# Projections unrolled, with the next batch's turns and the first group's row maxima among their units

**Trace summary.** The page is one execution under the profiler, slowest core; times in us unless marked ns, Lnnn a source line. Parts: engine busy times, 40 slices in busy tenths (PEclk is TensorE's granted clock), DMA queues, the critical chain, the costliest instruction groups (busy, mean ns, idle before and its releaser), DMA issues. The chain is left out here.

```text
span 3092.6 us, 45090 instructions
## 1 busy us (share of the span) xinstructions
PE 2872.8 (93%) x16692; PEld 2043.1 (66%) x16692; DVE 1510.6 (49%) x3062; ACT 1044.2 (34%) x1443; POOL 1383.4 (45%) x701
## 2 busy tenths in 40 slices
PE   3999999989998999699999999999999959999997
PEld 1888778878887888455555555555555537777775
DVE  4212222131113111276666666666666536778785
ACT  1222221121222111055555555555555521121121
POOL 2322232241224122167777777776777722344342
PEclk7999999999998999799999999999999979999998
DMA  7444333233333444644444555544444253544541
GB/s 236 163 163 160 145 136 136 109 128 144 122 126 112 174 172 167 159 103 114 111 111 111 119 121 124 121 118 110 114 110 111 63 168 105 153 124 127 160 122 55
DMA packets 153889, 404.22 MB, mean 131 GB/s; under 512 B 21756, under 2 KB 57012, under 8 KB 152712
## 3 DMA queue, kind: packets, MB, share of 16 engines
q1 hardware_dynamic: 123416, 292.05, 27.9%
q10 hardware_dynamic: 30320, 110.15, 15.9%
HBM read 270.41 MB, written 131.20 MB: 130 GB/s over the span
## 5 line engine op out<-in xcount | busy, mean ns | idle before, releaser
L908 ACT ACTIVATE prob<-ps_s 128x1024 f32<-128x1024 f32 (+3 forms) x768 | 597.8, 811 | 500.1 <-PE ps_s L1030 425.7
L426 POOL TENSOR_TENSOR w_lo<-w_raw,w_hi 128x1024 fp32r<-128x1024 f32 x96 | 231.0, 2407 | 844.4 <-ACT w_hi L473 844.4
L611 PE MATMUL ps_u<-h_hi,w_hi 128*128 128x512 f32 x1536 | 604.4, 394 | 0.0
L611 PE MATMUL ps_u<-h_hi,w_lo 128*128 128x512 f32 x1536 | 599.7, 390 | 0.0
L611 PE MATMUL ps_u<-h_lo,w_hi 128*128 128x512 f32 x1536 | 599.3, 390 | 0.0
L864 POOL TENSOR_TENSOR added<-added,prob 128x2048 f32<-128x2048 f32 (+1 forms) x128 | 550.1, 4298 | 11.1 <-ACT prob L908 10.9
L1000 PE MATMUL ps_r<-k_st,q_st 96*128 96x512 f32 (+2 forms) x1536 | 499.8, 381 | 42.7 <-DMA v_sb<-v_tok 28.2
L1030 PE MATMUL ps_s<-q_st,k_st 97*128 97x512 f32 (+2 forms) x1536 | 458.0, 380 | 30.1 <-ACT prob L908 25.0
L548 DVE SCALAR_TENSOR_TENSOR qk_lo<-ps_u,bias_col,qk_hi 128x512 fp32r<-128x512 f32 x128 | 96.1, 751 | 671.9 <-ACT qk_hi L449 671.9
L1000 PEld LDWEIGHTS ps_r<-k_st,q_st 96*128 96x128 f32 x1536 | 273.3, 193 | 205.4 <-issue 68.4
L952 DVE TENSOR_REDUCE part_high<-ps_r 128x1 f32<-128x512 f32 x512 | 340.7, 686 | 99.3 <-PE ps_r L1000 92.2
(11 more groups left out here) (165 smaller groups left out, 3054.3 us busy)
## 6 DMA issues: line engine op xcount, KB each, us to landing
q_st<-qk_split ACTq DMA_DIRECT2D x90, 512.0 KB, 7.5
k_st<-qk_split ACTq DMA_DIRECT2D x90, 512.0 KB, 13.8
w_raw<-w_cols SPq DMA_DIRECT2D x72, 512.0 KB, 3.6
qk_split<-qk_hi SPq DMA_DIRECT2D x64, 512.0 KB, 2.6
qk_split<-qk_lo SPq DMA_DIRECT2D x64, 512.0 KB, 3.4
xn<-in_L_attn_x SPq DMA_DIRECT2D x8, 2048.0 KB, 13.0
v_tok<-v_out SPq DMA_DIRECT2D x32, 512.0 KB, 2.7
wm<-in_L_wmod SPq DMA_DIRECT2D x8, 2048.0 KB, 8.5
```

Source lines behind the costliest of these rows:

```text
L426: nc.gpsimd.tensor_tensor(w_lo[:, m], w_raw[:, m], w_hi[:, m].bitcast(F32), ALU.subtract).then_inc(w_lo_done, 1)
L611: last = nc.tensor.matmul(ps_u[u % 2][:], w[:, m, k], h[:, k, tok], start=k == 0 and j == 0, stop=k == KT - 1 and j == 2)
L908: nc.scalar.activation(prob[:, buffer_of(t, k), 2 * pair:2 * pair + 2, off:], ps_s[pair][:, :, off:], ACT.Exp, scale=SCALE).then_inc(exp_d ...
```

**Starting point.**

| | before |
|---|---|
| median of 3 runs | 3092.21 us (3089.04 to 3093.09) |
| profiled execution, own time | 3094.35 us |
| its span | 3092.6 us |
| TensorE matmul busy | 2872.8 us, 93% |
| VectorE, ScalarE, GpSimd busy | 1510.6, 1044.2, 1383.4 us |
| mean granted TensorE clock | 0.961 |

**Reference program.**

```python
mod = (_silu(L0_c) @ L0_wmod).reshape(L0_c.shape[0], 6, 1, -1)
h = _layernorm(x, axis=-1) * (1 + ca) + sa
q = (h @ Wq.T + bq).reshape(b, l, heads, hd).transpose(0, 2, 1, 3)   # k and v likewise
scores = jnp.einsum('bhqd,bhkd->bhqk', q, k) / math.sqrt(hd)
att = jax.nn.softmax(jnp.where(causal, scores, -jnp.inf), axis=-1)
out = jnp.einsum('bhqk,bhkd->bhqd', att, v)
...
```

**Change tried.** Project is unrolled over all 32 groups. Its units go by token half (v, q, k of the first 512 tokens, then of the second). The 16 turns of h for the next batch are put between matmuls of the last units of the batch before and the first units of its own. Weights and the first half of x are loaded, turned and normalised in prepare; the second half is normalised while the first units run. Attention's slot 0 of q and k and the buffers of the row maxima now live from the start; q and k of group 0 are loaded in the last batch, and the row products of group 0 (all but the last four) are made there, one after each unit. In attend, group 0's first pair takes the four left, its second none, and group 1's row products come two at a time from the third pair on. The load of group 2 is asked for at the fifth step of group 0 instead of the first.

```diff
+def row_plan(TT, CT, QC, HG):
+    def heads_of(i, ch):
+        together = 2 if ch == i // CT and i % CT < 2 else 1
+        return [tuple(range(h, h + together)) for h in range(0, HG, together)]
+    def taken_in_turn(*lists):
+        out = []
+        for group in zip_longest(*lists):
+            out += [use for use in group if use is not None]
+        return out
+    high = []
+    for i in range(CT, TT):
+        high += taken_in_turn(*([(i, ch, hs) for hs in heads_of(i, ch)] for ch in range(QC)))
+    low = taken_in_turn([(i, 0, hs) for i in (0, 1) for hs in heads_of(i, 0)], [(3, 0, hs) for hs in heads_of(3, 0)])
+    low += [(2, 0, hs) for hs in heads_of(2, 0)]
+    return high, low, len(low) - HG
...
@@ -159,7 +209,10 @@
                     sp.dma_start(up_in[:, :, copy, e * R:(e + 1) * R], lb[e]).then_inc(small_loaded, 16)
             for k in range(KT):
                 sp.dma_start(wm[:, k], wm_view[:, k, 0:2 * D]).then_inc(wm_loaded[k], 16)
-            s["load_x"](sp, 0)
+            s["load_x"](sp, 0, [0])
+            for m in range(3):
+                sp.dma_start(w_nat[:, m], weights[m].rearrange("(g p) n -> g p n", p=P)[0]).then_inc(nat_loaded, 16)
+            s["load_x"](sp, 0, [1])
...
                 nc.vector.tensor_copy(rows[part], ps_mod[part]).then_inc(rows_ready, 1)
+            dve.wait_ge(x_loaded[0], 16)
+            for t in range(HALF):
+                for i in range(2):
+                    nc.vector.bn_stats(x_stats[:, t, i], xn[:, t, i * (D // 2):(i + 1) * (D // 2)]).then_inc(x_chain, 1)
+            dve.wait_ge(x_chain, 2 * HALF)
+            for t in range(HALF):
+                nc.vector.bn_aggr(x_mv[:, t], x_stats[:, t].rearrange("p a b -> p (a b)")).then_inc(x_chain, 1)
+            dve.wait_ge(x_chain, 3 * HALF)
+            nc.vector.tensor_scalar_add(x_mv[:, :, 1], x_mv[:, :, 1], EPS).then_inc(var_ready, HALF)
+            dve.wait_ge(rstd_ready, 1)
+            for t in range(HALF):
+                nc.vector.tensor_scalar(xn[:, t], xn[:, t], x_mv[:, t, 0:1], x_rstd[:, t:t + 1], ALU.subtract, ALU.mult)
             dve.wait_ge(small_done, KT + 2)
             src = ps_small[:, 0:MR].rearrange("p (b v k) -> p b v k", b=NB, v=2)
...
+    UNITS = [(m, ch) for ch in range(QC) for m in range(3)]
+    NU = len(UNITS)
...
+    TURN_AHEAD = {2: (0, 1), 3: (2, 3, 4), 4: (5, 6, 7)}
+    SPLIT_AHEAD = {3: (0, 1, 2, 3, 4), 4: (5, 6, 7)}
+    TURN_REST = {0: (8, 9, 10), 1: (11, 12, 13), 2: (14, 15)}
+    TURN_FIRST = {1: (8, 9, 10), 2: (11, 12, 13, 14, 15)}
+    def tiles(n, u, ahead):
+        b, g = divmod(n, KT)
+        if g == KT - 1 and b < LAST:
+            return [(b + 1, i) for i in ahead.get(u, ())]
+        if g == 0:
+            return [(b, i) for i in (TURN_REST if b > 0 else TURN_FIRST).get(u, ())]
...
+    high, low, EARLY = row_plan(TT, CT, QC, HG)
+    rows0 = [("row",) + use for use in high + low[:EARLY]]
+    rows0.insert(len(high) + 3, ("turn",))
+    place = {use: n for n, use in enumerate(rows0)}
+    FIRST_ROW = NG - (KT - 2)
+    def rows_in(n, u):
+        if n < FIRST_ROW:
+            return []
+        at = NU * (n - FIRST_ROW) + u
+        return rows0[at:at + 1] if at < NU * (KT - 2) - 1 else rows0[at:]
...
-        def batches(eng, body):
-            body(0, first=True)
-            with eng.Fori(1, NB - 1) as b:
-                body(b)
-            body(NB - 1, last=True)
...
+            def store(n, m):
+                done = (q_stored, k_stored)[m - 1]
+                sp.wait_ge(unit_free, units_upto(n, m, QC - 1))
+                sp.dma_start(qk_split[n, 2 * (m - 1)], qk_hi[:, m - 1].bitcast(F32)).then_inc(done, 16)
+                sp.dma_start(qk_split[n, 2 * (m - 1) + 1], qk_lo[:, m - 1].bitcast(F32)).then_inc(done, 16)
+            def load_slot():
+                for at, part in ((0, 0), (1, 1), (2, 0)):
+                    sp.dma_start(slot_q[at * HD:(at + 1) * HD].bitcast(F32), qk_split[0, part].rearrange("(h d) n -> d h n", d=HD)).then_inc(slot_loaded, 16)
+                for at, part in ((0, 2), (1, 2), (2, 3)):
+                    sp.dma_start(slot_k[at * HD:(at + 1) * HD].bitcast(F32), qk_split[0, part].rearrange("(h d) n -> d h n", d=HD)).then_inc(slot_loaded, 16)
...
+            def modulate(b, i):
+                k = i % KT
                 cols = mod1_col[:].rearrange("p (b v k) -> p b v k", b=NB, v=2)
-                for i in range(NH):
-                    half, k = divmod(i, KT)
-                    dve.wait_ge(h_turned, NH * b + i + 1)
-                    dve.wait_ge(h_lo_done, NH * b + i + 1)
-                    nc.vector.tensor_scalar(h_full[:, i % 3], ps_h[i % 2][:], cols[:, b, 1, k:k + 1], cols[:, b, 0, k:k + 1],
-                                            ALU.mult, ALU.add).then_inc(h_full_done, 1)
...
+                dve.wait_ge(h_turned, NH * b + i + 1)
+                if NH * b + i > 2:
+                    dve.wait_ge(h_lo_done, NH * b + i - 2)
+                nc.vector.tensor_scalar(h_full[:, (NH * b + i) % 3], ps_h[i % 2][:], cols[:, b, 1, k:k + 1], cols[:, b, 0, k:k + 1],
+                                        ALU.mult, ALU.add).then_inc(h_full_done, 1)
...
-            def batch(b, first=False, last=False):
-                for i in range(NH):
-                    half, k = divmod(i, KT)
-                    if k == 0:
-                        pe.wait_ge(xn_ready, TT * b + (half + 1) * (TT // QC))
-                    pe.wait_ge(h_full_done, NH * b + i + 1)
-                    for t in range(BANK // P):
-                        done = nc.tensor.transpose(ps_h[i % 2][:, t * P:(t + 1) * P], xn[:, half * (BANK // P) + t, k * P:(k + 1) * P], ident[:])
-                    done.then_inc(h_turned, 1)
...
+            def turn_h(b, i):
+                half, k = divmod(i, KT)
+                if k == 0 and b + half > 0:
+                    pe.wait_ge(xn_ready, TT * b + half * HALF)
+                if NH * b + i > 1:
+                    pe.wait_ge(h_full_done, NH * b + i - 1)
+                for t in range(HALF):
+                    last = nc.tensor.transpose(ps_h[i % 2][:, t * P:(t + 1) * P], xn[:, half * HALF + t, k * P:(k + 1) * P], ident[:])
+                last.then_inc(h_turned, 1)
+            def unit(n, u, between):
+                m, ch = UNITS[u]
+                b, g = divmod(n, KT)
+                if ch == 0 and n > 0:
+                    pe.wait_ge(w_lo_done, 3 * (n - 1) + m + 1)
+                if n == 0 and u == 2:
+                    pe.wait_ge(third_lo, 1)
+                if m == 0 and g == 0 and n + ch > 0:
+                    pe.wait_ge(h_lo_done, NH * b + KT * (ch + 1))
+                if NU * n + u > 1:
+                    pe.wait_ge(unit_free, NU * n + u - 1)
+                tok = slice(ch * BANK, (ch + 1) * BANK)
+                for k in range(KT):
+                    if NU * n + u == 0:
+                        pe.wait_ge(h_lo_done, k + 1)
+                    for j, (w, h) in enumerate(((w_hi, h_hi), (w_lo, h_hi), (w_hi, h_lo))):
+                        last = nc.tensor.matmul(ps_u[u % 2][:], w[:, m, k], h[:, k, tok], start=k == 0 and j == 0, stop=k == KT - 1 and j == 2)
+                    if k == KT - 1:
                         last.then_inc(unit_done, 1)
...
+                    for i, at in enumerate(between):
+                        if k == i * (KT - 1) // len(between):
+                            turn_h(*at)
...
-                    unit(0)
-                    unit(1)
-                    unit(2)
-                    turn_v(0)
-                    turn_v(1)
...
+            for i in range(KT):
+                turn_h(0, i)
+            for n in range(NG):
+                b, g = divmod(n, KT)
+                for u in range(NU):
+                    unit(n, u, tiles(n, u, TURN_AHEAD))
+                    if u in (1, 4):
+                        turn_v(n, u // 4)
+                    if u > 2 and n + 1 < KT:
+                        turn_w(n + 1, u - 3)
+                    if u == 2 and b == LAST:
+                        more_mod(g)
+                    for use in rows_in(n, u):
+                        if use[0] == "turn":
+                            turn_max(use)
+                        else:
+                            row(use)
...
     SHARE = (2, 2, 1, 1, 1)
+    FIRST_SHARE = ((1, 1, 1, 1, 1), (0,) * 5) + ((2, 2, 2, 2, 2),) * (PAIRS - 2)
     def strewn(t):
-        out = [("row", t) + u for u in low[EARLY:]] if t >= 0 else []
+        out = [("row", t) + u for u in low[EARLY:]]
         ahead = [("row", t + 1) + u for u in high + low[:EARLY]] if t + 1 < NG else []
-        turn_low = [("turn", t, 0)] if t >= 0 else []
+        turn_low = [("turn", t, 0)]
+        if t == 0:
+            out, turn_low = out + turn_low, []
         out += ahead[:LAG] + turn_low + ahead[LAG:len(high) + LAG]
         return out + ([("turn", t + 1, 1)] + ahead[len(high) + LAG:] if ahead else [])
...
         todo, out = strewn(t), []
```

(234 more changed lines are left out.)

454 lines of the change are left out of this document (204 added, 250 removed).

**Estimate beforehand.** It took TensorE to limit the projections, with losses at the edges of batches and stages. Batch edges 47, start 8 and passage to attention 4 summed to 59 us off 3092, giving 3033 us, range 3014 to 3058.

**After the run.** New time over old: 0.9843, so faster.

| | before | after |
|---|---|---|
| median | 3092.65 us (4 runs, 3089.04 to 3095.56) | 3044.68 us (4 runs, 3042.88 to 3046.44) |
| span of the profiled execution | 3092.6 us | 3041.3 us |
| mean granted TensorE clock | 0.961 | 0.975 |

The ratio is 0.9843 (95% interval 0.9831 to 0.9854): 48 us less. 3033 us had been forecast.

The account below looks back on a forecast made before the run.

Parts of the forecast that it names:

- the start: Before the first projection product: units start once half the tokens are ready, 8 us saved.
- the three batch edges: Turns of h strewn over the previous batch's last units: 14 to 16 us saved at each edge, about 47 in all.
- the passage to attention: From last projection into attention: 71 us against 87 before, 16 gained less 12 for moved row products, 4 net.
- the row products in the last batch: Group 0's row products, 23 us at a clock of 0.50 before, would cost about 12 us at full clock there.
- TensorE limits the projections: In the projections: one instruction starts 0.23 us after the other, no wait inside a group; losses lie at batch and stage edges.
- the rival: In each of 192 units a subtraction, eviction or store queue comes 0.4 us late: 77 us, time 3112; chance of slower 0.04.
- The wait that I expected for the second half's tokens: At the start: the second unit waits for the other half's normalisation (statistics, power, about 6 us of scaling).
- The wait of 28 us for the next group's load: In the passage: TensorE's 28 us idle mostly stays, now for group 1's load, needed from group 0's third pair.
- The term that failed: In the passage, after 28 us of waiting: 15 us of work done in 30 at half clock, then 13 more.
- unrolling by itself costs nothing: Project's loops: unrolling priced at nothing, since they show no gap between groups.

**Why the prediction was right on the whole and wrong in two of its terms.**

The time fell by 48 us (3092.65 to 3044.68), where 59 had been forecast. The main cause of the 48 us: TensorE's idle and half-clock stretches at the edges of batches and stages were filled with work or emptied of it, and a change of placement took a good part of this back. In the traces, by place: the start gives 12.5 us (the third unit ended at 104.25 us, now the fourth starts at 91.7), the three batch edges about 50 (three times 22.4 plus a slow restart of 1.2, against 7 us of strewn turns each), the passage to attention 28; the row products in the last batch cost about 9 (its groups with them took 37.7 to 38.3 us, and one without them 36.63), and the slower matmuls 34. That is some 48 of the 50 us by which the first score of attention's group 1 came sooner (1302.80 instead of 1352.54). The turns, the placement and the order of group 1's row products were each tried alone; the shares of the start and of the rest of the passage are read from the two traces.

1. *Right: TensorE limits the projections, and its loss lies at the edges.* In the kernel after it waits nowhere between the start of the fourth unit and the last projection. So the rival, something late by 0.4 us in every unit, did not come about (its time should have read 3110 us, 3033 and 77, and not 3112). With the turns of h put back into a block at each edge the kernel took 3075.53 us in one run instead of 3044.68; in its trace the edges cost 38 us more, of which 31 were left at the end. The 47 us forecast for the edges were met (50: some 38 from the strewing, 12 from a shorter block), but I gave all to the strewing. A quarter came from normalising the next batch's tiles in groups 1 to 4, so that the last one no longer stood between the last unit and the first modulation.

2. *Right, but low: the start, 8 us forecast, 12.5 measured.* The wait that I expected for the second half's tokens is there, 5.1 us, but scaling four tiles took 2.98 us, not 6. I had taken 1.5 us for a tile from the mean of eight in the kernel before. Three of those took 2.8 us each, and those are the three that ran while GpSimd subtracted the weights' high part; the other five took 0.8 each, as all four did here. The rest of the 4.5 us I can't place.

3. *Missized: the passage to attention, 16 us forecast, 28 measured.* From the last projection to group 1's first score it was 84.9 us (I had 87, the end of a stretch 2 us further on) and is 56.7 instead of 71. The wait of 28 us for the next group's load stays, as forecast. The term that failed is what follows it: I gave it 43 us, 30 of them at half clock, as the half clock (0.50, that is 1.2 GHz) had lasted 28.5 us after TensorE's restart before (1296.2 to 1324.7). It took 27.8 us, and the half clock ended some 4 us after the wait, at 1278.8. TensorE had restarted with scores at 1256, so the clock came back 23 us after the restart, although TensorE had no work in 9 of them. With group 1's row products spread over group 0 as in every other group, the kernel took 3044.0 us. So at most 3 us of the gain are in their order; 23.1 us of it are the row products that left the passage, where they ran at a clock of 0.50. Among the projections they cost about 9 us, where 12 had been forecast.

4. *Wrong: that unrolling by itself costs nothing, because the loops show no gap between groups.* This was true of the loops and missed what came with the change. Each projection matmul now starts 0.2343 us after the one before it instead of 0.2269, and a group takes 34.60 us instead of 33.55: 34 us. The cause of nearly all of it is not the unrolled code but the addresses. The weights and h, the moving operand, started at the same place modulo 512 bytes before; the change moved the weights out of project and left the two 416 bytes apart. With h moved by 96 bytes, which makes the two agree again, the same unrolled kernel took 3013.9 us and a group 33.62 (of the 31 us won back, the projections have 26 in the traces; what the other 5 are is not shown); with h and the weights moved to disagree in the kernel before, that one took 3124.4 instead of 3094.1. That it is the distance of the two is the simplest reading of seven placements; a rule by h's place alone isn't ruled out. The Trainium skill, in TensorE: Matmul & The Clock Gate, "Step-by-step: what each phase is for", says that "Loading the next tile's weights doesn't steal SBUF read bandwidth from the running matmul". In the traces a weight load of 0.19 us does lie inside each matmul's time, and with the places in agreement the step is 0.2269 us. Whether the weight load takes the 0.0074 us more (3% of the step) that another placement costs, which would go against that sentence, no run here shows; by which mechanism the addresses act stays open.

So that the forecast of 3033 came within 12 us of the time is in part luck: a cost of 34 us that it put at nothing was made up for in part by gains that it had some 23 us too small (the passage with its row products 15 or 16, the start 4.5, the edges 3). The kernel with agreeing addresses took 3013.9 us, 19 below the forecast and just outside its range of 3014 to 3058.

**What to carry to other kernels.**

When a change moves buffers, compare the step from one matmul to the next, or the length of a whole group, in a stretch without waits; a loss of 3% in a step showed here in no wait and in no busy share (TensorE was busy all the time in both kernels). Where weights and moving operand are both float32r tiles in SBUF, it is worth one run to let them start at the same place modulo 512 bytes: 96 bytes of free space ahead of h gave 1% of this kernel.

A block of work between two loops is worth its length less what the same work costs among matmuls (22.4 against 7 us here); look also at what else stands in that gap, here one tile's normalisation.

**What the runs showed of the hardware.**

- float32r matmuls of 128x512 with a new weight load each, back to back at full clock: 0.2269 to 0.2273 us from start to start in the three kernels whose operands start alike modulo 512 bytes, 0.2333 in the three where they are 448 or 480 bytes apart, 0.2343 at 416. If it is the distance that decides, its period isn't 64 bytes, as 448 is a multiple of 64; distances of 128 and 256 weren't tried, so whether it is 512 or one of these stays open. In the last stage of both kernels, where the two operands agree, the step is 0.227 us too.
- The TensorE clock came back to 1.00 some 23 us after a restart with a 9 us hole behind it, and 28.5 us after one with none. In the kernel with h moved by 96 bytes, TensorE restarted at 1229.6 us with the same work as in the kernel after; the clock was 1.00 from 1233.6 to 1240.5, 0.50 again to 1254.1, and 1.00 from there on. So the same work after a restart met a different clock in two traces.
- VectorE's scaling of a 128x1024 float32 tile took 2.8 us in the three cases of the kernel before in which a subtraction of GpSimd ran beside it, and 0.8 us in the five others.
